# Keys and values ahead of the norm, norm tiles in pairs on two engines, and another order of expert tiles, in a four-layer gated cross-attention model

**Trace summary.** One profiled execution on the slowest core, in us unless ns is written; L12 is line 12 of the kernel. 1 busy time (PEld: TensorE's weight loads), 2 busy tenths in 40 slices (PEclk: granted clock), 3 DMA queues, 4 the chain that ended last, 5 costly groups with the idle time before them and its releaser, 6 DMA issues.

```text
span 2734.5 us, 50832 instructions
## 1 busy us (share of the span) xinstructions
PE 1947.9 (71%) x17290; PEld 1483.9 (54%) x17290; DVE 1684.5 (62%) x4244; ACT 1184.7 (43%) x2864; POOL 1058.6 (39%) x959
## 2 busy tenths in 40 slices
PE   0235567496599957875689968899839998486586
PEld 0212226354477845654577845676638777364363
DVE  8889853537533458876533457888765444677444
ACT  5212320043365635553455636767624333453251
POOL 4199300000266435651266424455404553241434
PEclk9756665598799978986799979999969999677799
DMA  4255219401488818765588818999947776363382
GB/s 130 25 182 217 92 49 296 147 0 66 164 272 259 265 41 229 199 190 149 201 257 242 251 40 182 235 223 239 210 157 220 238 235 197 91 159 111 113 259 91
DMA packets 423976, 473.37 MB, mean 173 GB/s; under 512 B 289216, under 2 KB 373114, under 8 KB 399260
## 3 DMA queue, kind: packets, MB, share of 16 engines
q1 hardware_dynamic: 352716, 388.42, 47.4%
q0 software_dynamic: 26304, 41.18, 7.6%
q10 hardware_dynamic: 44784, 41.55, 5.4%
HBM read 306.10 MB, written 97.86 MB: 148 GB/s over the span
## 4 chain that ended last, share of the span: by engine, by line
PE 33%; DVE 19%; DMA 14%; issue 11%; ACT 6%; POOL 5%; DVEq 4%; POOLq 2%; another core or an unknown queue 2%; SPq 2%; ACTq 2%; PEld 1%; PEldq 0%
PE ps L194 7%; PE ps L195 6%; PE ps L196 6%; PE ps L1069 6%; DMA residual_rows<-arena 6%; PE ps L1086 4%; DMA arena<-arena 3%; POOL residual_rows L1194 2%; DVE arena L1780 2%; DMA arena<-s_kernel 1%; PE ps L302 1%; ACT arena L1748 1%; DMA arena<-split_experts 1%; DMA arena<-normed_rows,arena 1%
## 5 line engine op out<-in xcount | busy, mean ns | idle before, releaser
L1069 PE MATMUL ps<-arena 128*128 128x256 f16 (+2 forms) x3864 | 455.0, 261 | 10.2 <-issue 5.1
L194 PE MATMUL ps<-arena 128*128 128x308 f16 (+6 forms) x1248 | 302.8, 268 | 169.9 <-DMA arena<-arena 36.4
L1137 DVE TENSOR_TENSOR arena<-ps,arena 128x256 f16<-128x256 f32 (+1 forms) x506 | 193.9, 383 | 318.0 <-ACT arena L1115 294.9
L1069 PEld LDWEIGHTS ps<-arena 128*128 128x128 f16 (+1 forms) x3864 | 341.3, 100 | 65.6 <-issue 18.8
L1086 PE MATMUL ps<-arena 128*128 128x256 f16 (+1 forms) x2574 | 374.9, 276 | 0.0
L1172 POOL DMA_INDIRECT arena<-normed_rows,arena x117 | 120.3, 1028 | 617.8 <-DVEq L538 474.4
L2745 POOL TENSOR_SCALAR w_raw<-w_raw 128x1024 f32<-128x1024 f32 (+5 forms) x168 | 168.7, 1061 | 406.5 <-DMA split_experts<-w_staged 327.7
L195 PE MATMUL ps<-arena 128*128 128x308 f16 (+6 forms) x1248 | 302.1, 267 | 0.0
L196 PE MATMUL ps<-arena 128*128 128x308 f16 (+6 forms) x1248 | 300.5, 266 | 0.0
L1086 PEld LDWEIGHTS ps<-arena 128*128 128x128 f16 (+1 forms) x2574 | 242.7, 99 | 39.5 <-DVE arena L1137 4.7
L2751 POOL TENSOR_TENSOR w_staged<-w_raw,w_staged 128x1024 f16<-128x1024 f32 (+3 forms) x136 | 254.9, 1892 | 12.3 <-issue 1.8
(11 more groups left out here) (356 smaller groups left out, 4473.5 us busy)
## 6 DMA issues: line engine op xcount, KB each, us to landing
arena<-split_experts SPq DMA_DIRECT2D x46, 1088.0 KB
arena<-split_experts SPq DMA_DIRECT2D x46, 1028.0 KB
w_raw<-in_we SPq DMA_DIRECT2D x32, 1024.0 KB
split_experts<-w_staged SPq DMA_DIRECT2D x32, 1024.0 KB, 4.7
arena<-s_kernel ACTq DMA_DIRECT2D x64, 512.0 KB, 5.1
arena<-split_experts SPq DMA_DIRECT2D x23, 1408.0 KB
arena<-split_experts SPq DMA_DIRECT2D x23, 768.0 KB
w_raw<-in_we SPq DMA_DIRECT2D x16, 704.0 KB
```

Of the source, the lines that this page charges most:

```text
L194: pe.matmul(out_ap, lhs(0), rhs(0), start=start, stop=False)
L1069: last = pe.matmul(F.up_out(t, j, g), F.wu(k, a_, g, d, j), F.xe[:, k, b_, d * w:(d + 1) * w], start=g == 0 and d == 0 and n == 0, stop=d ...
L1137: dve.tensor_tensor(F.hh[0:m, r, 1, 0:w], hf, F.hh[0:m, r, 0, 0:w], ALU.subtract).then_inc(F.s_h, 1)
```

**Old kernel.**

| | before |
|---|---|
| time, median of 3 | 2718.35 us |
| the profiled execution | 2736.31 us, span 2734.5 us |
| mean granted clock | 0.834 |
| PE busy | 1947.9 us (71%) |
| DVE busy | 1684.5 us (62%) |
| ACT busy | 1184.7 us (43%) |
| POOL busy | 1058.6 us (39%) |
| chain that ended last | PE 33%, DVE 19%, DMA 14%, issue 11%, ACT 6%, POOL 5% |

**Computes.**

```python
def layernorm(x):                       # no affine in layers 1 to 3
    return (x - mean(x)) / sqrt(var(x) + 1e-5)

for l in (1, 2, 3):                     # 16 heads of 64, 8 heads of 128, 8 heads of 64
    h = layernorm(x)
    q, k, v = h @ Wq, ctx @ Wk, ctx @ Wv
    # l == 2 folds the batch into the attention: 8 x 77 = 616 keys for every query
    x = x + tanh(g_xattn[l]) * (softmax(q @ k.T * scale) @ v @ Wo + bo)
    h = layernorm(x)
    p, e = top_k(softmax(h @ Wr), 2)    # 8 experts (16 small ones and a shared one in l == 3)
    x = x + tanh(g_ffn[l]) * sum_of_two_experts(h, p, e)
```

**Modification.**

- The norm works on pairs of tiles. DVE normalises the even tile and ACT the odd one (scale rstd, bias -mean*rstd, a product that DVE now forms behind the reciprocal); four transposes fill one bank, and one ACT and one DVE instruction of 512 columns drain it. The loops are unrolled. ACT runs a small square root ahead of its wait for the variance.
- The affine norm ahead of the MLP of layer 0 no longer multiplies by rows: its gain and bias are transposed into columns once, and are applied when the bank is drained, by ACT for the high half and by two DVE instructions in the bank for the low half.
- In layers 1 to 3, keys and values (in layer 2 the sixteen key entries alone) are computed in a part ahead of the norm. The clearing of the key tile moves with them, and the norm's kept tiles lie elsewhere in the arena.
- Single expert tiles stand at 0, 4, 8, 11, 14, 18 and 22 instead of 2, 5, 8, 11, 14, 17 and 20.

```diff
--- before.py
+++ after.py
@@ -218,16 +218,20 @@
 
 
             stat_runs = 0
+            var_runs = 0
             tile_runs = 0
+            PAIRS = NT // 2
             var, std = sem("norm_var_ready"), sem("norm_std_ready")
-            xn, full, hi = sem("norm_tile_ready"), sem("norm_tile_transposed"), sem("norm_hi_ready")
+            xn, xa = sem("norm_even_tile_ready"), sem("norm_odd_tile_ready")
+            full, hi = sem("norm_pair_transposed"), sem("norm_hi_ready")
             free = credit("norm_bank_free", 4)
 
             def __init__(self, name, src, keep=None, affine=None, reloads=0, route=None, stats=True):
                 self.stats = stats
                 self.src, self.keep, self.affine, self.reloads, self.route = src, keep, affine, reloads, route
-                self.rs = Norm.stat_runs
+                self.rs, self.rv = Norm.stat_runs, Norm.var_runs
                 Norm.stat_runs += 1
+                Norm.var_runs += 1 if keep is None else 2
                 self.rt = None
 
             def dve_stats(self, ts=slice(0, NT)):
@@ -256,78 +260,90 @@
                 dve.wait_ge(self.std, self.rs + 1)
                 dve.reciprocal(rstd[:, ts], sm[:, 3, ts])
                 dve.drain()
+                if self.keep is not None:
+                    dve.scalar_tensor_tensor(sm[:, 5], mean[:], -1.0, rstd[:], ALU.mult, ALU.mult).then_inc(self.var, 1)
 
             def act_stats(self, ts=slice(0, NT)):
-                act.wait_ge(self.var, self.rs + 1)
+                act.activation(sm[:, 7, 0:1], eps_t[:], ACT.Sqrt)
+                act.wait_ge(self.var, self.rv + 1)
                 act.activation(sm[:, 3, ts], sm[:, 2, ts], ACT.Sqrt, bias=eps_t[:, 0:1]).then_inc(self.std, 1)
 
-            def normalise(self, dst, t):
-                return dve.tensor_scalar(dst, self.src[:, t, :], mean[:, bass.ds(t, 1)],
-                                         rstd[:, bass.ds(t, 1)], ALU.subtract, ALU.mult)
-
-            def dve_low(self, i):
-                for k in range(4):
-                    t = 4 * i + k
-                    dve.wait_ge(self.hi, self.rt + t + 1)
-                    dve.tensor_tensor(xT[:, 1, :, bass.ds(t * P, P)], ps[:, k, 0:D].rearrange("p (c n) -> p c n", c=KD),
-                                      xT[:, 0, :, bass.ds(t * P, P)], ALU.subtract).then_inc(self.free, 1)
-
-            def dve_kept(self, i):
-                for k in range(4):
-                    self.normalise(self.keep[:, 4 * i + k, :], 4 * i + k).then_inc(self.xn, 1)
+            def bank(self, p):
+                return ps[:, p % 4, :].rearrange("p (c n) -> p c n", c=KD)
+
+            def halves(self, p, h):
+                return xT[:, h, :, 2 * p * P:2 * (p + 1) * P]
+
+            def dve_low(self, p):
+                dve.wait_ge(self.hi, self.rt + p + 1)
+                if self.affine:
+                    for c in range(KD):
+                        v = self.bank(p)[:, c, :]
+                        dve.tensor_scalar(v, v, self.affine[0][:, c:c + 1], self.affine[1][:, c:c + 1], ALU.mult, ALU.add)
+                    dve.drain()
+                dve.tensor_tensor(self.halves(p, 1), self.bank(p), self.halves(p, 0), ALU.subtract).then_inc(self.free, 1)
 
             def dve_tiles(self):
-                if self.keep is not None:
-                    self.dve_kept(0)
-                    with dve.Fori(0, NT // 4 - 1) as i:
-                        self.dve_kept(i + 1)
-                        self.dve_low(i)
-                    self.dve_low(NT // 4 - 1)
-                    return
-                g, b = self.affine
-                with dve.Fori(0, NT // 4) as i:
-                    for k in range(4):
-                        self.normalise(xn[:, k], 4 * i + k)
-                    dve.drain()
-                    dve.tensor_tensor(xn[:], xn[:], bcast(g, 4), ALU.mult)
-                    dve.drain()
-                    for k in range(4):
-                        dve.tensor_tensor(xn[:, k], xn[:, k], b, ALU.add).then_inc(self.xn, 1)
-                    self.dve_low(i)
-
-            def pe_tile(self, t, k, src):
-                pe.wait_ge(self.xn, self.rt + t + 1)
-                pe.wait_ge(self.free, self.rt + t + 1)
-                for c in range(KD):
-                    m = pe.transpose(ps[:, k, c * P:(c + 1) * P], src[:, c * P:(c + 1) * P], ident)
-                m.then_inc(self.full, 1)
+                if self.affine:
+                    dve.wait_ge(kg.s_t, 2)
+                    dve.tensor_copy(sm[:, 6, 0:2 * KD], ps[:, 7, 0::P])
+                    dve.drain().then_inc(kg.s_k, 1)
+                for p in range(self.PAIRS):
+                    t = 2 * p
+                    dve.tensor_scalar(self.keep[:, t, :], self.src[:, t, :], mean[:, t:t + 1], rstd[:, t:t + 1],
+                                      ALU.subtract, ALU.mult).then_inc(self.xn, 1)
+                    if p >= 2:
+                        self.dve_low(p - 2)
+                for p in range(self.PAIRS - 2, self.PAIRS):
+                    self.dve_low(p)
 
             def pe_tiles(self):
-                if self.keep is not None:
-
-                    for t in range(NT):
-                        self.pe_tile(t, t % 4, self.keep[:, t, :])
-                        if self.route and t >= 4:
-                            self.route.logits(t - 4, self)
-                    if self.route:
-                        for t in range(NT - 4, NT):
+                if self.affine:
+                    for n, at in enumerate((R_GF, R_GF, R_BF, R_BF)):
+                        c = n % KD
+                        m = pe.transpose(ps[:, 7, n * P:(n + 1) * P], row(at)[:, c * P:(c + 1) * P], ident)
+                    m.then_inc(kg.s_t, 1)
+                for p in range(self.PAIRS):
+                    pe.wait_ge(self.xn, self.rt + p + 1)
+                    pe.wait_ge(self.xa, self.rt + p + 1)
+                    pe.wait_ge(self.free, self.rt + p + 1)
+                    for q in range(2):
+                        for c in range(KD):
+                            m = pe.transpose(self.bank(p)[:, c, q * P:(q + 1) * P],
+                                             self.keep[:, 2 * p + q, c * P:(c + 1) * P], ident)
+                    m.then_inc(self.full, 1)
+                    if self.route and p >= 2:
+                        for t in (2 * p - 4, 2 * p - 3):
                             self.route.logits(t, self)
-                    return
-                with pe.Fori(0, NT // 4) as i:
-                    for k in range(4):
-                        self.pe_tile(4 * i + k, k, xn[:, k])
+                if self.route:
+                    for t in range(NT - 4, NT):
+                        self.route.logits(t, self)
+
+            def act_hi(self, p):
+                act.wait_ge(self.full, self.rt + p + 1)
+                if self.affine:
+                    for c in range(KD):
+                        m = act.activation(self.halves(p, 0)[:, c, :], self.bank(p)[:, c, :], ACT.Identity,
+                                           scale=self.affine[0][:, c:c + 1], bias=self.affine[1][:, c:c + 1])
+                else:
+                    m = act.activation(self.halves(p, 0), self.bank(p), ACT.Copy)
+                m.then_inc(self.hi, 1)
 
             def act_tiles(self):
-                with act.Fori(0, NT // 4) as i:
-                    for k in range(4):
-                        t = 4 * i + k
-                        act.wait_ge(self.full, self.rt + t + 1)
-                        settled(act)
-                        act.activation(xT[:, 0, :, bass.ds(t * P, P)], ps[:, k, 0:D].rearrange("p (c n) -> p c n", c=KD),
-                                       ACT.Copy).then_inc(self.hi, 1)
+                act.wait_ge(self.var, self.rv + 2)
+                if self.affine:
+                    act.wait_ge(kg.s_k, 9)
+                for p in range(self.PAIRS):
+                    t = 2 * p + 1
+                    act.activation(self.keep[:, t, :], self.src[:, t, :], ACT.Identity, scale=rstd[:, t:t + 1],
+                                   bias=sm[:, 5, t:t + 1]).then_inc(self.xa, 1)
+                    if p >= 2:
+                        self.act_hi(p - 2)
+                for p in range(self.PAIRS - 2, self.PAIRS):
+                    self.act_hi(p)
 
         def norm_stage(n, stage):
-            n.rt = Norm.tile_runs * NT
+            n.rt = Norm.tile_runs * Norm.PAIRS
             Norm.tile_runs += 1
             prog["dve"] += [n.dve_stats, n.dve_tiles]
             prog["act"] += [n.act_stats, n.act_tiles]
@@ -353,9 +369,12 @@
                                                   "tokens_ready", "lists_ready", "slots_ready",
                                                   "weights_ready", "weights_listed", "rows_ready")]
 
+        SINGLE_AT = (0, 4, 8, 11, 14, 18, NTILE - 1)
+
         def tile_number(t):
 
-            return PAIRS + t // 3 if t % 3 == 2 else t - t // 3
```

(66 more changed lines are left out.)

**Forecast.** Bound taken: DVE, ACT and PE in short steps behind one another at half clock where stages meet. 9 + 8 - 3 + 8 + 13 + 10 = 45 us, less 5 for collisions: 2678 us, range 2658 to 2701.

**Effect.** Faster: a run takes 1.3% less time than it did.

| | before | after |
|---|---|---|
| first comparison, median | 2719.51 us (4 runs) | 2686.68 us (4 runs, 2674.44 to 2692.88) |
| ratio, 95% interval | | 0.9867 [0.9844, 0.9891] |
| repeated on another occasion, median | 2730.37 us (17 runs) | 2694.89 us (5 runs, 2686.67 to 2696.65) |
| ratio, 95% interval | | 0.9864 [0.9839, 0.989] |
| span of the profiled execution | 2734.5 us | 2691.0 us |

What follows compares the result with a forecast made beforehand.

Steps and rivals of the forecast that it cites:

- The table load out of the path: In eight norms, issuing the 1.28 us table load ahead of the variance saves about 1.2 us each, 9 us.
- Pairs in the four norms that are neither affine nor ahead of routing: In n0 to n3, each engine needs about 1 us per pair, so about 2 us less per norm, 8 us.
- Nothing in the routing norms: In the four norms ahead of routing, PE also carries the logits, so pairs gain nothing.
- The affine norm: Ahead of the first MLP, 25.7 us becomes 17 to 18 at about 2 us of DVE per pair, 8 us less.
- The new product: In nine norms, the new mean product costs 0.3 us each, 3 us slower.
- Keys and values ahead: Between norm and first query matmul: attention 1 gains 7 us, attention 3 about 4, attention 2 gains 2; 13 us.
- The mechanism for layer 2, late statistics: In attention 2, held ACT drains sixteen key entries, statistics start about 10 us later, 14 us go; gain 2 after the clock.
- The tile order: In three expert stages, single first and last tiles drop a gather and a scatter: 3 to 4 us each, 10 us.

**Why the prediction was right, and where its terms were off.**

The change was forecast to take 40 us off, to 2678 us; it took 33 to 36 us off (2686.68 us, a ratio of 0.9867, and 0.9864 when repeated). The main cause is the norm: with the norm alone changed the kernel is 28.6 us faster (0.9895 [0.987, 0.9921]). By the traces that is seven table loads off the path (9.1 us), pairs of tiles in the routing norms with a higher clock (10 us), pairs in the other norms (8 us) and in the affine one (7.6 us), less a new stall of 4.3 us, 30 us together. With keys and values ahead of the norm alone (the lead) the kernel is 7 us faster (0.9974 [0.9956, 0.9992]), and with the tile order alone 7 us (0.9973 [0.9956, 0.999]). The parts add to 43 us and the whole gives some 36, a gap that the intervals just leave open. By the traces 4 us of it are counted twice: the lead alone also takes the table load of three norms off the path. The rest is layer 2, which is 4 to 7 us longer with the lead and the norm together. The 28.6 us of the norm and 7 of the order make up the whole, and the lead on top of them about nothing, give or take some 10 us.

- **The table load out of the path, 9 us.** Right in size, in seven norms and not in eight. With nothing but the small square root ahead of the wait the kernel was 9.8 us faster (0.9964 [0.9947, 0.9981]). DVE's wait for the square root went from 1.74 to 0.37 us in four norms and to 0.5 us in three, 9.1 us. It shows as a full gain; in those places DVE, ACT and PE all stand still. The Trainium skill ("ScalarE: Activation LUTs", "What ACT_TABLE_LOAD costs") gives about 1283 ns for the load and adds a drain of about 1380 ns; the load agrees (1.28 us in every row), but only 1.2 to 1.4 us came off the wait here, so the drain's share does not show on this path.
- **Pairs in the four norms that are neither affine nor ahead of routing, 8 us.** Right. From the reciprocal to DVE's first instruction behind the norm they took 12.0, 12.7, 12.4 and 12.6 us before, and 10.4, 10.6, 10.4 and 10.5 us with the norm alone changed, 7.8 us. A pair takes 0.97 us, near the 1 us that was read from the rows. ACT's normalisation, with scale and bias by pointer, takes 0.59 us for 256 columns and runs in 0.49 us steps in a row of three (1.58 us). By the same page of the Trainium skill (same section) such an instruction takes about 280 + 0.833 x 256 + 93 = 586 ns, an estimate from its figures, with 93 ns of overlap; the trace agrees.
- **Nothing in the routing norms.** This step failed. It reasoned that PE, which also does the logits, is the limit there, and that its work stays. Over most of the norm DVE was the limit: it took 3.0 us for four tiles without waiting for another engine, PE 2.7 us, and PE then paused for DVE (0.15 to 0.2 us after every fourth tile). Only in the last four tiles PE's 0.67 us a tile set the pace, and that was its time at the granted clock of 0.50. Pairs bring DVE to 0.97 us for two tiles, and the clock rises within the norm. From the reciprocal to the first MAX8, 13.9, 14.2, 13.8 and 12.9 us became 11.05, 11.6, 10.8 and 11.3 us with the norm alone changed: 10 us, more than any other term. The clock was 0.50, 0.50, 0.50 and 0.67 before and 0.80, 0.73, 0.84 and 0.73 after. In the last of the four it hardly changed, and the gain is 1.6 us; so an estimate, 1.6 us for the shorter steps in each of the four, gives them some 6 us of the 10 and the clock 4. The same old norm in layer 3 took 12.9 us where the clock rose near its end and 13.9 us in another kernel where it did not, which fits. What brings the rise is not shown. Ahead of it PE ran twelve transposes in a row, where before it had paused 0.55 us after eight; but the old norm of layer 3 has that pause in both cases, with the rise and without it, and no run changed the pauses alone.
- **The affine norm, 8 us.** Right: 26.6 us became 18.9 us, at the forecast 2 us of DVE for a pair.
- **The new product, 3 us against.** Mis-sized. It was charged at 0.3 us in nine norms; from the reciprocal to the first normalised tile pass 0.42 us, against 0.33 us before, so it costs 0.1 us each, under 1 us in all, which is already in the spans above.
- **Keys and values ahead, 13 us.** Half of it alone, and about nothing on top of the norm. Run alone the lead gave 7 us; the heads of the attentions show 3.2 in layer 1, 3.8 in layer 3 and 0 in layer 2, where 7, 4 and 2 were forecast. In each layer 1.4 us of this is the table load, which ACT makes at the end of the lead and no longer behind the variance. In layer 1 the keys and values delay the statistics by 8 us (they start 12.0 us behind the issue of the loads instead of 4.1), not by 1 us. The barrier that ends the expert stage lies ahead of the lead, so ACT, which issues the loads, frees the lead only behind them, and the statistics need to wait only 4.1 us for data. The work was moved, and little more of it than fits in those 4 us left the path. In layer 2 ACT's sixteen drains take 14.2 us ahead of the norm in the whole change, and took 13.7 us behind it in the kernel before: nothing could be gained. The mechanism for layer 2, late statistics, was in the prediction; that it holds for layer 1 too was missed.
- **The tile order, 10 us.** 7 us (interval 3 to 12). Where in the stage it arises was not isolated.
- **A stall that the prediction did not have.** At the end of layer 1's expert stage, the one with a second branch for the dense case, ACT goes on 6.1 to 6.2 us after its last load issue in the kernels with the new norm; in those with the old one the barrier is open within 0.7 us (2.8 us behind the first issue, which takes 2.1). This delays the statistics, or the lead ahead of them, by 4.3 us or more (8.4 us behind the loads instead of 4.1 without the lead). All four profiled executions with the new norm have it, and none of the four with the old one. It is in the chain of waits as 6.12 us of "issue". The code differs in length and place there. The Trainium skill ("Runtime: NRT & Kernel Launch", "Instruction fetch mechanics") says that a taken branch to code outside the two pages at hand waits for a fetch; that fits, but a block moves on the instruction queue 6 to 7 us behind the loads in every kernel, with the stall and without it, and no run moved the code alone, so this cause is argued and not shown.
- **Layer 2 in the whole change.** The attention's exponentials start 64.2 us behind the loads, against 57.2 us with the norm alone changed, where the stall is the same. With the old norm the lead made no difference there (59.1 against 59.3). The clock is part of the 7 us, and not through the lead: behind the norm it was granted 0.66 in the first 10 us in the whole change and 0.67 also in the same kernel without the lead of layer 2, and 1.00 with the norm alone changed. Against the kernel without that lead the whole change is 3.8 us longer to the exponentials and 4.9 us to the next norm. Whether leaving the lead of layer 2 out would pay is open: the timed ratio without it, 0.989 [0.985, 0.9929], shows no gain, and one of 8 us lies just outside it.

That the sum came out near the forecast is in part luck: 10 us of routing norms were not counted, and against them stand 13 us for the lead, which on top of the norm gave about nothing, and 4 us for a stall that was not seen.

**What to carry to other kernels.**

Before an engine is called the limit of a stretch, compare the steps of all of them over the same tiles, look which one never waits, and read PE's step with its clock: here DVE took 3.0 us for four tiles and PE 2.7 us, at half of its clock. Work that is moved into a wait gains little more than the wait is long, counted from the barrier in front of the moved work: here 4 us of waiting for data could not hide 8 to 15 us of it. When parts of a change are timed alone, look whether two of them remove the same wait: here the lead and the new norm both took the table load off the path. A function table that is loaded ahead of the wait for its data was a cheap gain here, 9.8 us for one line, where everything else stood still.

**What the hardware showed.**

- In three of the four routing norms the same 128 matmuls and transposes ran at a granted clock of 0.50 from end to end with tiles of 128 rows, and in the first at 0.53 and then 1.00 with pairs. In the fourth the old norm took 12.9 us with the clock at 0.67 in one kernel and 13.9 us with 0.50 in another.
- ACT's way from the end of an if/else to the next barrier went from at most 0.7 to 6.1 us with the norm in pairs, in all four profiled executions, with no data to wait for.
- The clock behind the same norm in layer 2 was 1.00 over the first 32 us with the norm alone changed, and 0.85 over the first 22 us in the whole change.
- In the kernel before, ACT's table load of 1.28 us stood behind the wait for the variance in seven norms. With the lead alone changed it stood ahead of that wait in the three attention norms, right behind ACT's last drain, with no line of the norm changed.
